# A gated attention block with token-mix FFN on 8 cores: another order of the last operations, and twelve ones matmuls in the tail

### What is the reference?

```python
x = x + tanh(g_xattn) * attention(layernorm(x), ctx, ctx)   # 16 heads of 16, window of +-64 tokens
h = layernorm(x)                                            # x: (16, 256, 256) float32
h_prev = shift h by one token, first row zero
xr = mu_r * h + (1 - mu_r) * h_prev
xk = mu_k * h + (1 - mu_k) * h_prev
r  = sigmoid(xr @ W_r.T)
y  = r * (square(relu(xk @ W_k.T)) @ W_v.T)
out = x + tanh(g_ffn) * y
```

### What does the change do?

Three ones matmul groups of four are added in TensorE's queue, all into the bank V, and `keep_warm` takes the bank as an argument. VectorE's queue has batch 1's mixes ahead of batch 0's `gated`. GpSimd's queue has batch 1's `x2_deviation` ahead of `gate_of(0, 1)`.

```diff
-    WARM_UPS, WARM_AFTER_KEYS, WARM_AFTER_X = 10, 2, 5
+    WARM_UPS, WARM_AFTER_KEYS, WARM_AFTER_X, WARM_AT_END = 10, 2, 5, 4
...
-            def keep_warm(n):
+            def keep_warm(n, bank):
                 ones = nc.const_aps.tensor(1.0, (P, 512), BF16)
                 for _ in range(n):
-                    nc.tensor.matmul(S2, ones[:, 0:P], ones, start=True, stop=True)
+                    nc.tensor.matmul(bank, ones[:, 0:P], ones, start=True, stop=True)
...
             ffn_values(0, 0)
             ffn_gate(0, 1)
+            keep_warm(WARM_AT_END, V)
             ffn_values(0, 1)
             x2_transposed(1, 0)
             x2_transposed(1, 1)
+            keep_warm(WARM_AT_END, V)
             ffn_keys(1, 0)
             ffn_keys(1, 1)
             ffn_gate(1, 0)
             ffn_gate(1, 1)
+            keep_warm(WARM_AT_END, V)
             for c in range(C):
                 ffn_values(1, c)
...
             for c in range(C):
                 x2_normalised(1, c)
             for c in range(C):
+                mix_keys(1, c)
+            for c in range(C):
+                mix_gate(1, c)
+            for c in range(C):
                 gated(0, c)
-            for c in range(C):
-                mix_keys(1, c)
-            for c in range(C):
-                mix_gate(1, c)
             for c in range(C):
                 gated(1, c)
...
-            for c in range(C):
-                gate_of(0, c)
+            gate_of(0, 0)
             for c in range(C):
                 x2_deviation(1, c)
+            gate_of(0, 1)
             for c in range(C):
                 gate_of(1, c)
```

More of the change, by code:

```diff
@@ L427, in ffn_values @@
                 to_tokens(CHUNK[b][c][:, 0:D], "vf", k_sq[b], c, vf_ready)
-            def keep_warm(n):
+            def keep_warm(n, bank):
                 ones = nc.const_aps.tensor(1.0, (P, 512), BF16)
                 for _ in range(n):
-                    nc.tensor.matmul(S2, ones[:, 0:P], ones, start=True, stop=True)
-            keep_warm(WARM_UPS)
+                    nc.tensor.matmul(bank, ones[:, 0:P], ones, start=True, stop=True)
+            keep_warm(WARM_UPS, S2)
             keys(0, 0)
             keys(0, 1)
-            keep_warm(WARM_AFTER_KEYS)
+            keep_warm(WARM_AFTER_KEYS, S2)
             pe.wait_ge(ident_done, 2)
             x_transposed(0)
-            keep_warm(WARM_AFTER_X)
+            keep_warm(WARM_AFTER_X, S2)
             queries(0, 0)
@@ L845, in _ @@
             for c in range(C):
-                gated(0, c)
-            for c in range(C):
                 mix_keys(1, c)
@@ L850, in _ @@
                 mix_gate(1, c)
+            for c in range(C):
+                gated(0, c)
             for c in range(C):
```

### Where does the old version spend its time?

One profiled execution on the slowest core, in us unless ns is written; L12 is line 12 of the kernel. 1 busy time (PEld: TensorE's weight loads), 2 busy tenths in 40 slices (PEclk: granted clock), 3 DMA queues, 4 the chain that ended last, 5 costly groups with the idle time before them and its releaser, 6 DMA issues.

```text
span 87.1 us, 1706 instructions; the slowest of 8 cores (83.0 to 87.1 us)
## 1 busy us (share of the span) xinstructions
PE 69.1 (79%) x577; PEld 47.0 (54%) x577; DVE 46.9 (54%) x212; ACT 33.3 (38%) x69; POOL 29.2 (34%) x65
## 2 busy tenths in 40 slices
PE   6945999799998878987785996975799954199950
PEld 2304764656666545654553764632599831199830
DVE  0340010499976776536696634749982717970070
ACT  6000203653336546645557548330364213015300
POOL 3073000019990441707180839176002053000220
PEclk9999999999999999999999999999999999655899
DMA  1969992000000000000000000000000000300003
GB/s 21 272 139 331 206 318 101 0 0 0 9 6 0 0 2 0 9 0 6 0 2 8 2 0 6 8 0 4 0 0 0 0 0 0 120 8 0 0 1 119
DMA packets 2553, 3.70 MB, mean 42 GB/s; under 512 B 432, under 2 KB 1136, under 8 KB 2544
## 3 DMA queue, kind: packets, MB, share of 16 engines
q1 hardware_dynamic: 2544, 3.58, 14.7%
HBM read 3.02 MB, written 0.52 MB: 41 GB/s over the span
## 4 chain that ended last, share of the span: by engine, by line
PE 64%; DVE 10%; ACT 7%; DMA 7%; issue 6%; POOL 2%; SPq 1%; DVEq 0%; ACTq 0%
PE ps L188 13%; PE ps L182 11%; PE ps L241 11%; DMA ctx_in<-ctx_t 7%; PE ps L406 6%; PE ps L343 5%; PE ps L385 5%; PE ps L250 4%; ACT probs L558 4%; PE ps L432 2%; PE ps L211 2%; PE ps L370 2%; DVE result L793 1%; POOL rstd L870 1%; ACT q_rows L528 1%
## 5 line engine op out<-in xcount | busy, mean ns | idle before, releaser
L715 DVE CUSTOM_DVE_ANT_0 masked<-ps,mask 128x192 bf16<-128x192 f32 x64 | 18.9, 351 | 7.1 <-PE ps L241 7.0
L241 PE MATMUL ps<-k_rows,q_rows 32*128 32x192 f32 x128 | 14.8, 346 | 3.2 <-ACT probs L558 2.5
L241 PEld LDWEIGHTS ps<-k_rows,q_rows 32*128 32x128 f32 x128 | 10.2, 184 | 7.8 <-issue 7.8
L250 PE MATMUL ps<-q_rows,k_rows 32*128 32x192 f32 x128 | 13.0, 347 | 0.0
L558 ACT ACTIVATE probs<-ps 128x768 f32<-128x768 f32 x12 | 9.7, 810 | 7.7 <-PE ps L250 7.7
L858 POOL TENSOR_SCALAR_AFFINE_SELECT probs<-probs 128x256 f32<-128x256 f32 (+1 forms) x14 | 7.1, 510 | 15.4 <-ACT probs L558 15.4
L250 PEld LDWEIGHTS ps<-q_rows,k_rows 32*128 32x128 f32 x128 | 8.8, 184 | 0.9 <-issue 0.9
L886 POOL TENSOR_SCALAR gate_r<-gate_r,half_gate 128x256 f32<-128x256 f32 x4 | 1.9, 478 | 18.8 <-ACT gate_r L591 18.8
L868 POOL TENSOR_SCALAR var<-mv 128x1 f32<-128x1 f32 (+1 forms) x6 | 2.0, 330 | 18.3 <-DVE mv L671 18.2
L182 PE MATMUL ps<-ctx_in,weight_k 128*128 128x256 f32 x16 | 6.0, 525 | 2.6 <-DMA ctx_in<-ctx_t 2.3
L406 PE MATMUL ps<-mix_k,weight_kf 128*128 128x128 f32 x32 | 5.9, 353 | 2.2 <-DVE mix_k L771 2.2
(11 more groups left out here) (68 smaller groups left out, 104.3 us busy)
## 6 DMA issues: line engine op xcount, KB each, us to landing
x_in<-x SPq DMA_DIRECT2D x2, 256.0 KB, 4.2
ctx_in<-ctx_t SPq DMA_DIRECT2D x2, 256.0 KB, 5.8
out<-result SPq DMA_DIRECT2D x4, 128.0 KB, 1.7
weight_k<-w_k SPq DMA_DIRECT2D x1, 256.0 KB, 3.6
weight_q<-w_q SPq DMA_DIRECT2D x1, 256.0 KB, 5.7
weight_v<-w_v SPq DMA_DIRECT2D x1, 256.0 KB, 6.5
weight_o<-w_o SPq DMA_DIRECT2D x1, 256.0 KB, 7.6
weight_kf<-w_kf SPq DMA_DIRECT2D x1, 256.0 KB, 7.6
```

The source lines that it names most:

```text
L241: return nc.tensor.matmul(score_banks(h)[:, l, c * BAND:(c + 1) * BAND], q_rows[b][lane, f, e, c * P:(c + 1) * P], k_rows[b][lane, f, e, c ...
L250: return nc.tensor.matmul(shifted_banks(h)[:, l, c * BAND:(c + 1) * BAND], k_rows[b][lane, f, e, c * P:(c + 1) * P], q_rows[b][lane, f, e, ...
L715: last = nc.vector.tensor_tensor_reduce(out=masked[:, h % 2, l, c, :], in0=score_banks(h)[:, l, c * BAND:(c + 1) * BAND], in1=mask[:, c, : ...
```

### What were the times without the change?

| | before |
|---|---|
| time, median of 3 runs (lowest, highest) | 88.77 us (88.73, 89.18) |
| the profiled execution's own time | 88.94 us |
| its span, slowest core (core 5) | 87.1 us |
| spans of all cores | 83.0 to 87.1 us |
| TensorE busy | 69.1 us (79%) |
| VectorE busy | 46.9 us (54%) |
| ScalarE busy | 33.3 us (38%) |
| GpSimd busy | 29.2 us (34%) |

### What was expected?

The prediction took every core's tail to be bound by the path from batch 1's second layernorm to its last matrix products. Queue order 2.1 plus clock 2.6 less ones 1.0 gave 3.7 us, so 85.0 us, between 84.2 and 86.5.

### Did it help?

Change in run time: -5.8%.

| | before | changed |
|---|---|---|
| time, median of 4 runs (lowest, highest) | 88.97 us (88.73, 89.19) | 84.10 us (83.37, 84.77) |
| ratio, 95% interval | | 0.9422 (0.9318 to 0.9526) |
| profiled execution's own time | 88.94 us | 83.37 us |
| its span, slowest core | 87.1 us (core 5) | 81.6 us (core 1) |
| spans of all cores | 83.0 to 87.1 us | 78.4 to 81.6 us |

A forecast was written before the change was run, and what follows sets the result against it.

The forecast's parts named there:

- Earlier keys by the queue order: Tail, batch 1 layernorm to token mix: GpSimd's deviation starts near 69.1 us, VectorE's token difference at 72.6, 2.1 us earlier.
- The clock stays up: Batch 1's last matmuls at 2.4 GHz: keys 1.8 us for 3.75, less 0.2 waiting, gates and values 3.5 for 4.36; 2.6 us.
- That the ones matmuls keep it up, together with the shorter wait: TensorE in the tail: ones matmuls and the shorter wait were together expected to keep 2.4 GHz, worth 2.6 us.
- Cost of the ones: TensorE's tail: the last four ones matmuls stand straight in the path, costing about 1.0 us, by five that took 1.40.
- the second group falls into a wait: TensorE's tail: the second four ones matmuls fall into a wait; the sum has no cost for them.
- The sum: Tail: 2.1 us from queue order plus 2.6 from the clock, less 1.0 for the ones, gives 3.7 us.
- From the sum to the time: Whole kernel: a gain of 3.7 us in the tail gives a time of 85.0 us, between 84.2 and 86.5.
- The case for slower: Tail: clock falls late as keys begin, stays low; 12.5 us from 73.8 on, about 91 us; chance of slower 0.03.

### Why the prediction had the direction right and the size and one reason wrong

The main cause of the gain is the new order of VectorE's and GpSimd's queues. Alone, without any ones matmul in the tail (the stretch from batch 1's first residual sum to the last result operation), it took the kernel from 87.38 to 82.05 us (ratio 0.9408, 0.9332 to 0.9485). It acts twice: batch 1's keys start 3.04 us sooner after batch 1's first residual sum (5.06 us instead of 8.10), and TensorE's wait gets so short that its granted clock stays at 1.00 (2.4 GHz) where it had been 0.50 (1.2 GHz), which gives 2.53 us more. The twelve ones matmuls take 1.56 us of that back. For the tail on the slowest profiled cores: 16.69 - 3.04 - 2.53 + 1.56 = 12.68 us.

- **Earlier keys by the queue order: forecast 2.1 us, measured 2.35 us** with the ones in place (8.10 to 5.75 us). Right in mechanism, the size 0.25 us short. With GpSimd's old order put back the tail grew from 12.68 to 13.63 us; 0.95 us is GpSimd's part. The rest, 1.40 us, is left for VectorE, whose part was not run by itself.
- **The clock stays up: forecast 2.6 us, measured 2.53.** Keys 3.75 to 2.11 us, gates and values 4.36 to 3.47, at a granted clock of 1.00 on every core. Right in size. The wait ahead of the fall, which the prediction's rows start too late to show, is there: from 72 to 76 us TensorE was busy for 0.92 us in the kernel before.
- **That the ones matmuls keep it up, together with the shorter wait: wrong.** The prediction gave them a part in it. Without them the clock stayed at 1.00 on all sixteen cores profiled and the kernel was 1.54 us faster than the changed one on the same chip (82.05, 83.59). They can do it: with the old order they kept the clock on six cores of eight, for 86.48 us against 87.65 (ratio 0.9797, 0.9696 to 0.9898). In the changed kernel there is nothing left for them to do. The Trainium skill ("TensorE: Matmul & The Clock Gate", Part 1) ties the clock to how busy TensorE has lately been, and both ways of filling the wait fit that; the order fills it with work that has to be done anyway.
- **Cost of the ones: forecast 1.0 us, measured 0.87 us for the last group**, which is in the path in full: without it the tail is 11.81 us for 12.68. The forecast was read from five ones that took 1.40 us in the timeline; the chain of waits has 1.19 us for the same five, and 1.09 us on core 0. That the second group falls into a wait is right. The first, which the prediction has inside its 2.1 us without a price of its own, costs 0.69 us, since it pushes back batch 0's values and the transposes behind them; it is why the earlier start came to 2.35 us and not to 3.04.
- **The sum: forecast 3.7 us, measured 4.01 us** on the slowest profiled core of each kernel (2.35 + 2.53 - 0.87).
- **From the sum to the time: this step failed.** The prediction took the tail's gain off the median time and left 0.8 us beyond it, down to 84.2 us, as if the slowest core reached the tail equally late in both kernels. It doesn't from one execution to the next: the slowest core of the profile before had its first attention scores at 15.86 us, that of the changed kernel at 14.27, and at 15.41 in another execution of it. That goes with when the context lands and with the rate of TensorE's first matmuls: the eight that make the attention's keys take from 1.99 to 3.78 us by core. Of the 1.17 us between the forecast gain and the measured 4.87 us, the terms above were 0.31 us short, and 0.86 us lie outside the tail. In a second set of runs the same two kernels were 3.79 us apart by the medians and 3.2 us (2.5 to 3.8) by the ratio, where the ratio of the first set gives 5.1 us (4.2 to 6.1); the tail's 4.01 us lies between. From the first set to the second the kernel before fell by 1.59 us (88.97 to 87.38) and the changed one by 0.51 us (84.10 to 83.59). So the extra 0.86 us did not come again, and no trace ties it to the change. Why the first set differs by just that much stays open: it has one trace of each kernel.
- **The case for slower**, a clock that falls late at the keys, was seen on no core in the six profiled executions with VectorE's new order.

Whether VectorE's reordering alone, with GpSimd's old order and no ones, would keep the clock was not tried.

### What carries over to other kernels?

When TensorE's clock falls in a stretch, look first at what the other engines' queues put ahead of the work that TensorE waits for: moving work with slack behind it shortens the path and may keep the clock as well. Filler matmuls belong only into a wait that is left after that, and each group is to be tried without: one that stands between two busy stretches costs its whole length (0.87 us here), and one ahead of work that another engine waits for costs most of it (0.69). Compare stretches inside the span, from a mark that both kernels share, where the start of the slowest core varies by more than the change is worth.

### What did the runs show of the hardware?

- With ones in the wait and the old order, six cores of one execution kept the clock and two fell to 0.50, at the same work and nearly the same waits (1.35 us ahead of the keys both on core 0, which fell, and on core 6, which held). A fill that is just enough was not reliable here.
- The record of the granted clock can read 1.00 where the matmuls run at about half rate. In the kernel before, core 5's eight matmuls of the attention's keys took 3.78 us and the two ones behind them 1.06 us, where core 0 took 1.99 and 0.60; the stretches of core 5 show 1.00 all through. In the changed kernel core 1's same two ones took 1.06 us where the record does show 0.50. The duration of a known group tells more than that column.
- Between the first attention scores and batch 1's residual the cores ran the same 52.0 us, within 0.05 us, over eight profiled executions, one core of one execution apart: 53.62 us, with the clock at 0.50 from 61 to 64.4 us, in code that is the same in every kernel here. All the other spread between cores came ahead of that stretch, and in the clock behind it.
